# Spectra of a Fourier layer stored in pairs of wavenumbers, with one negation, and GpSimd's scaling held behind VectorE's table copies

## The chip, the cores and the metric

The kernel runs on one core of one Trainium2 chip. The metric is the device time of one execution in microseconds; the figure for the kernel before is the median of three runs.

## The reference

The input x is (32, 16, 256, 256) in f32. Two layers follow each other, each with a skip connection around it:

```python
x = x + conv3x3(groupnorm(x))      # 3x3 kernels mixed from 4 by an attention per sample
x = x + laplace(groupnorm(x))      # 8 groups of 2 channels, no scale, no bias
# laplace:
alpha = fft2(x)                                     # b i o x, per channel
S = einsum('ikpq,oikp,xikq->oxik', residue, A, Bm)  # 16 x 16 channels for each wavenumber
out1 = einsum('biox,oxik->bkox', alpha, S)          # channels mixed per wavenumber
x1 = ifft2(out1).real
# x2: a second term from the poles, a product of small matrices and exponentials
return x1 + x2 / Nx / Ny
```

The phase around the change computes S and `out1` and adds the skip connection in the space of wavenumbers. It works with real cosine and sine parts, so that one complex product is four real ones.

## The kernel before

Four phases run one after another. `statistics_phase` takes means and variances of x. `wave_phase` computes the first layer and the forward transforms for the 32 samples, and stores the coefficients in HBM (`coef`). `mixing_phase` mixes the channels for each wavenumber. `inverse_phase` transforms back and writes the output.

In `mixing_phase` the partitions are 8 rows of wavenumbers y times 16 channels. There are 32 groups g of 8 rows. A group has 4 units u of 32 wavenumbers x, and a unit has two halves x (0 and 1) of 16; U = 4g + u. The values of a group lie in the tiles D, 128 x (32 samples n x 128), in f32; `half_block` picks the 32 columns of a half (16 cosines, then 16 sines of them, as two blocks f of 16). Per unit the engines do this, each in its own order, tied together by semaphores:

- TensorE: `coefficients` of the next unit (96 matmuls, L1432), `products` of half 0 (96 matmuls, L1465, of which six are at L1461 once in a group), `rest` (4 matmuls, L1441), `products` of half 1 (96 matmuls).
- ScalarE: `empty` of the coefficients' high parts out of PSUM into Sc (L1352, 4 operations), `high` for half 0 (L1335), `empty` of their low parts (4 more), `spread` (one copy, L1359), `high` for half 1, `spread`.
- VectorE, per half: `finish` for two blocks f (L1299), `low` for the next unit's half (L1275, L1276, L1278), `spread` (three copies of 32 partitions, L1285, from Sc into the block diagonal SB). After unit 1 `twins` follows, 8 operations that complete the next group's band table bd. Once in a group L1296 corrects one column, and L1309 copies 4 numbers.
- GpSimd, per half: `raw`, the scaling of the half block of D by the standard deviation for the skip connection (L1400), and for the first two units `band` (L1394), a quarter of the next group's band table.

`high` stores a half block, times H_SCALE = 0.25, as f16 in HL; `low` stores what f16 left out of it. `finish` adds psX, times `back_g`, to the scaled half block. The products need the spectra as (cosine, sine) for one matmul and as (minus sine, cosine) for the other, so HL holds three parts one after another: minus sine, cosine, sine. The two operations L1276 and L1278 fill the first, for the high and for the low part. The wait counts tie these: `low` waits for `h_high`, `raw` waits for `h_low`, `finish` for `raw_ok` and `mixed`, the products for `s_spread`, `s_corner` and `h_ok`.

SyncE loads and stores D a half group at a time (2 MB each).

Of the kernel before, what the change touches and what calls it, by code (L numbers as in the profile page):

```python
# [17 lines left out]
B, C, H, W = 32, 16, 256, 256  # L18
# [4 lines left out]
P = 128  # L23
PIX = H * W
# [24 lines left out]
H_SCALE = 0.25  # L49
ALU = mybir.AluOpType  # L50
# [477 lines left out]
def wave_phase(nc, io, keep, const):  # L528


    with ExitStack() as ctx:
# [112 lines left out]
        def _(dve):  # L644
# [32 lines left out]
            def body(n, s, last):  # L677
# [26 lines left out]
                for q, (j0, j1) in enumerate(GROUPS):  # L704
                    rows = min(RO * j1, H) - RO * j0
                    slot = (s + q) % 2
                    dve.wait_ge(half_ok, PAIRS * n + q + 1)
                    if q == 0 and not last:

                        take_values(n + 1)  # L710
                    for h, op in enumerate((ALU.add, ALU.subtract)):
                        ins = dve.tensor_tensor(Y[:, h, :, RO * j0:RO * j0 + rows].rearrange("p o y -> p y o"),  # L712
                                                psV[:, slot, 0, 0:rows * C].rearrange("p (y o) -> p y o", o=C),
                                                halves[:, slot, 0:rows * C].rearrange("p (y o) -> p y o", o=C), op)
                    ins.then_inc(v_emptied, 1)
                    dve.wait_ge(v_emptied, PAIRS * n + 2 + q + 1)
                    for h in range(2):
                        for g in range(NG):
                            ins = dve.bn_stats(st[:, g, h, q], Y[:, h, 2 * g:2 * g + 2, RO * j0:RO * j0 + rows])  # L719
                    if q == NGR // 2:  # L720

                        dve.wait_ge(r_done, n + 1)
                        dve.wait_ge(rr_stored, 16 * n + 16)
                        dve.tensor_scalar(rr[:], psS[:, P:2 * P], 0.5 / PIX, None, ALU.mult).then_inc(rr_ok, 1)
                lk(ins)
                sv = st[:].rearrange("p g h q (e v) -> p (g h) (q e) v", e=2)
                cmv, sqv = (t.rearrange("p g h q -> p (g h) q") for t in (cm, sq))
# [28 lines left out]
                lk(dve.tensor_tensor(sm[:, 6], sm[:, 6], sm[:, 5], ALU.add))  # L756
                lk(dve.tensor_scalar(sm[:, 6], sm[:, 6], 0.5, None, ALU.mult))
                lk(dve.reciprocal(r2[:], sm[:, 6]))
                dve.tensor_scalar(r2[:], r2[:], back, None, ALU.mult).then_inc(scale_ok, 1)
                dve.tensor_copy(keep["std2"][:, bass.ds(n, 1), :], sm[:, 6:7])  # L760
                for g in range(4, NG):
                    take_mean(g - 2)
# [29 lines left out]
            for_samples(dve, body)  # L792
            dve.wait_ge(r_done, B + 1)
            dve.wait_ge(rr_stored, 16 * B + 16)
            dve.tensor_scalar(rr[:], psS[:, P:2 * P], 0.5 / PIX, None, ALU.mult).then_inc(rr_ok, 1)

        @block.gpsimd
        def _(pool):
# [228 lines left out]
def mixing_tables(nc, io, keep, A16, T16, back, lift, stdp, same):  # L1027


    with ExitStack() as ctx:  # L1030
# [28 lines left out]
        def _(dve):  # L1059
# [74 lines left out]
            split(v(T32), most_x[:, 0].rearrange("p (a b o) -> p a b o", a=1, o=1).broadcast_to([P, C, P, 2]), v(T16[:, 0]), v(T16[:, 1]))  # L1134
            link(dve.tensor_tensor(kv[:], keep["std2"][:], c_("keep8").rearrange("p (o g) -> p o g", o=1).broadcast_to([P, B, NG]), ALU.mult))
            link(dve.tensor_reduce(stdp[:], kv[:], AX.X, ALU.add))

        @block.scalar
        def _(act):
# [27 lines left out]
def mixing_phase(nc, io, keep):  # L1167
    with ExitStack() as ctx:
# [6 lines left out]
        mixing_tables(nc, io, keep, A16, T16, back, lift, stdp, same)  # L1175

        D = [sb(f"D{r}", [P, B, P]) for r in range(4)]
        high_low = [sb16(f"HL{r}", [P, 2, 2, 3, HEADS * B]) for r in range(2)]
        Sc = [sb16(f"Sc{r}", [P, 2, 2 * UB, 32]) for r in range(2)]
        SB = [sb16(f"SB{r}", [P, 2, UB, P]) for r in range(2)]  # L1180
        bd = [sb16(f"bd{r}", [P, 2, 2, C, P]) for r in range(2)]
# [14 lines left out]
        def half_block(g, s, u, x):  # L1196

            a = 64 * (u % 2) + 32 * x
            return D[2 * s + u // 2][:, :, a:a + 32]

        def loaded(g, s):
            return 8 * g + 16 - 8 * s
# [35 lines left out]
        def _(dve):  # L1238
# [28 lines left out]
            def low(g, s, u, x):  # L1267

                X = 2 * (NU * g + u) + x
                v = half_block(g, s, u, x).rearrange("p n l -> p l n")  # L1270
                both = lambda part: high_low[x][:, part, :, 1:3].rearrange("p q c n -> p q (c n)")
                turned = lambda part: high_low[x][:, part, :, 0]
                sine = lambda part: high_low[x][:, part, :, 2]
                dve.wait_ge(h_high, X + 1)
                dve.scalar_tensor_tensor(out=both(1), in0=v, scalar=H_SCALE, in1=both(0), op0=ALU.mult, op1=ALU.subtract).then_inc(h_low, 1)  # L1275
                dve.tensor_scalar(turned(0), sine(0), -1.0, None, ALU.mult)  # L1276
                dve.wait_ge(h_low, X + 1)
                dve.tensor_scalar(turned(1), sine(1), -1.0, None, ALU.mult).then_inc(h_ok, 1)  # L1278

            def spread(U, u, x):  # L1280

# [44 lines left out]
        @block.scalar  # L1326
        def _(act):

            def high(g, s, u, x):

                X = 2 * (NU * g + u) + x
                if u % 2 == 0 and x == 0:
                    act.wait_ge(d_in[2 * s + u // 2], loaded(g, s))
                act.wait_ge(mixed, 4 * (NU * g + u) + 2 * x + 2)
                act.activation(high_low[x][:, 0, :, 1:3].rearrange("p q c n -> p q (c n)"), half_block(g, s, u, x).rearrange("p n l -> p l n"), ACT.Identity,  # L1335
                               scale=H_SCALE).then_inc(h_high, 1)

            def columns(u, f, part):

                m0 = 16 * (f // 2) + 8 * (f % 2)  # L1340
                return Sc[u % 2][:, part, :, m0:m0 + 8]

            def empty(U, u, part):

                for f in range(4):
                    if part == 0:
                        if f == 0:
                            act.wait_ge(s_spread, 2 * U + 2)
                        act.wait_ge(s_filled, 4 + 4 * U + f + 1)
                    else:  # L1350
                        act.wait_ge(s_rest, 4 * U + f + 1)
                    ins = act.activation(columns(u, f, part), psG[:, f].rearrange("p (k n) -> p n k", k=8), ACT.Identity)  # L1352
                    ins.then_inc((s_high, s_low)[part], 1)

            def spread(U, u, x):

                act.wait_ge(s_low, 4 + 4 * U + 4)
                act.wait_ge(mixed, 4 * U + 2 * x + 2)
                act.activation(SB[x][96:P, :, :, 96:P], Sc[u % 2][96:P, :, UB * x:UB * (x + 1), :], ACT.Identity).then_inc(s_corner, 1)  # L1359

            act.wait_ge(cleared, 3)
            high(0, 0, 0, 0)
            high(0, 0, 0, 1)
            for part in range(2):
                empty(0, 0, part)
            for x in range(2):
                spread(0, 0, x)

            def body(g, s, last):
                for u in range(NU):  # L1370
                    U = NU * g + u
                    if last and u == NU - 1:
                        continue
                    nxt = (g, s, u + 1) if u < NU - 1 else (g + 1, 1 - s, 0)
                    empty(U + 1, u + 1, 0)
                    high(*nxt, 0)
                    empty(U + 1, u + 1, 1)
                    spread(U + 1, u + 1, 0)
                    high(*nxt, 1)
                    spread(U + 1, u + 1, 1)  # L1380

            for_samples(act, body)

        @block.gpsimd
        def _(pool):
# [9 lines left out]

            def raw(g, s, u, x):

                pool.wait_ge(h_low, 2 * (NU * g + u) + x + 1)
                v = half_block(g, s, u, x)
                pool.tensor_tensor(v, v, stdp[:].rearrange("p (n o) -> p n o", o=1).broadcast_to([P, B, 32]), ALU.mult).then_inc(raw_ok, 1)  # L1400

# [16 lines left out]
        def _(pe):  # L1418
# [25 lines left out]
            def products(g, s, u, x):  # L1444

                U = NU * g + u
                pe.wait_ge(s_spread, 4 + 2 * U + x + 1)
                pe.wait_ge(s_corner, 2 * U + x + 1)
                pe.wait_ge(h_ok, 2 * U + x + 1)
                hl, S = high_low[x], SB[x]  # L1450
                for f in (2 * x, 2 * x + 1):
                    pe.wait_ge(out_ok, 4 * U + f + 1)
                    acc = psX[:, f].rearrange("p (c b n) -> p c b n", c=2, b=HEADS)
                    moving = [hl[:, r, f % 2].rearrange("p c (b n) -> p c b n", n=B) for r in range(2)]
                    for b in range(HEADS):
                        terms = ((0, 0), (0, 1), (1, 0))
                        if u == 0 and x == 0 and f == 0 and b == 0:

                            for q in range(2):
                                for t, (p, r) in enumerate(terms):  # L1460
                                    pe.matmul(acc[:, q, 0], S[:, p, q], moving[r][:, 1 + q, 0], start=(t == 0), stop=(t == 2))  # L1461
                            continue
                        for q in range(2):
                            for t, (p, r) in enumerate(terms):
                                mm = pe.matmul(acc[:, :, b], S[:, p, 2 * (HEADS * (f % 2) + b) + q], moving[r][:, 1 - q:3 - q, b],  # L1465
                                               start=(q + t == 0), stop=(q + t == 3))
                    mm.then_inc(mixed, 1)

# [282 lines left out]
```

## Time and profile before

| | |
|---|---|
| median of 3 runs | 7898.61 us (7896.03 to 7911.0) |
| profiled execution, its own time | 7912.89 us |
| its span | 7910.2 us |
| mean granted clock of TensorE | 0.913 |
| mixing phase, first to last L1299 | 4023.8 to 6223.1 us |

The profile comes from one execution. It gives for each engine when each instruction began and how long it took, and from the semaphores which engine released a waiting one. A group of rows by line gives busy time, mean duration and idle time ahead of it. A matmul's row holds its own latency too, so the distance between starts tells the rate.

### The profile page before, as it was taken

How to read it: one execution, taken by the hardware profiler on the slowest of the kernel's cores; microseconds unless marked ns; L12 is line 12 of the kernel's file. 1: busy time of each engine (PE TensorE's matmuls, PEld its weight loads, DVE VectorE, ACT ScalarE, POOL GpSimd, SP SyncE). 2: the span in 40 equal slices, each digit the busy share in tenths (PEclk: the TensorE clock that was granted, in tenths of full speed). 3: DMA queues.
4: the chain of work that ended last, by engine and by line, in shares of the span. 5: the costliest groups of instructions: out<-in, count | busy, mean ns of one | idle time of the engine just before them, and what ended most of it. 6: DMA issues, size and time to landing. Idle time of an engine off the chain costs nothing. (4 is left out here: it accounts for less than half of the span.)

```text
span 7910.2 us, 207487 instructions
## 1 busy us (share of the span) xinstructions
PE 6266.3 (79%) x84432; PEld 5313.3 (67%) x84432; DVE 6051.0 (76%) x12809; ACT 3653.4 (46%) x4761; POOL 1746.4 (22%) x675
## 2 busy tenths in 40 slices
PE   0028888888888888889068888888888499999999
PEld 0027777777777777778046666666666388888888
DVE  8957777777777777777999999999999755555555
ACT  0024444444444444444056666676667433333333
POOL 4612212222222222221033333333333100000000
PEclk9989999999999999999578888888888699999999
DMA  8845555555555555553023323323323356666665
GB/s 344 333 71 99 99 96 101 102 101 101 98 96 97 91 97 98 102 102 73 22 98 130 127 111 130 130 108 130 129 111 128 100 155 171 170 170 170 170 170 149
DMA packets 925195, 1004.85 MB, mean 127 GB/s; under 512 B 65070, under 2 KB 903342, under 8 KB 903470
## 3 DMA queue, kind: packets, MB, share of 16 engines
q1 hardware_dynamic: 924334, 992.40, 47.4%
q8 instruction: 658, 10.78, 0.6%
q14 instruction: 203, 1.66, 0.1%
HBM read 587.44 MB, written 404.82 MB: 125 GB/s over the span
## 5 line engine op out<-in xcount | busy, mean ns | idle before, releaser
L1465 PEld LDWEIGHTS psX<-HL,SB 128*128 128x128 f16 x24384 | 967.6, 111 | 492.8 <-issue 360.1
L844 PE MATMUL psV<-ws,X 128*128 128x96 f16 x24768 | 1107.7, 209 | 234.9 <-issue 121.8
L844 PEld LDWEIGHTS psV<-ws,X 128*128 128x128 f16 x24768 | 1096.9, 100 | 244.5 <-issue 127.7
L803 POOL TENSOR_TENSOR X<-raw_x,X 128x2048 f16<-128x2048 f32 x192 | 683.2, 3559 | 2518.0 <-ACT raw_x L922 2518.0
L1465 PE MATMUL psX<-HL,SB 128*128 128x64 f16 x24384 | 994.3, 213 | 268.9 <-DVE SB L1285 221.3
L1285 DVE COPY SB<-Sc 32x2048 f16<-32x2048 f16 x768 | 1047.9, 1364 | 8.6 <-ACT Sc L1352 1.6
L934 ACT ACTIVATE halves<-psV 128x480 f32<-128x480 f32 (+2 forms) x544 | 312.2, 574 | 1293.5 <-PE psV L844 842.2
L1400 POOL TENSOR_TENSOR D<-D,stdp 128x1024 f32<-128x1024 f32 x256 | 562.0, 2195 | 1373.8 <-DVE HL L1275 1373.8
L1335 ACT ACTIVATE HL<-D 128x1024 f16<-128x1024 f32 x256 | 518.0, 2024 | 734.5 <-PE psX L1465 598.5
L859 PE MATMUL psV<-const,U 128*128 128x128 f32 x4096 | 551.0, 297 | 142.1 <-DVE U L712 118.7
L859 PEld LDWEIGHTS psV<-const,U 128*128 128x128 f32 x4096 | 534.0, 212 | 182.5 <-DVE U L712 123.2
L1676 PEld LDWEIGHTS psB<-inv,Zr 128*128 128x128 f32 x4096 | 618.2, 191 | 52.6
L1617 DVE SCALAR_TENSOR_TENSOR O<-psB,bt,hb 128x256 f32<-128x256 f32 x512 | 247.7, 484 | 513.9 <-ACT hb L1644 513.9
L1676 PE MATMUL psB<-inv,Zr 128*128 128x128 f32 x4096 | 622.1, 274 | 0.0
L1674 PE MATMUL psB<-Tm,E 128*128 128x256 f32 x2048 | 611.7, 380 | 0.0
L881 PEld LDWEIGHTS psC<-tab_y,U 128*128 128x128 f32 x4096 | 485.0, 193 | 187.0 <-ACT U L958 180.0
L1432 PE MATMUL psG<-T,bd 128*128 128x64 f16 x12288 | 419.8, 199 | 225.1 <-DVE bd L1263 144.8
L719 DVE BATCH_NORM_STATS2 st<-U 128x6 f32<-128x60 f32 (+1 forms) x4608 | 577.1, 204 | 9.9
L1352 ACT ACTIVATE Sc<-psG 128x512 f16<-128x512 f32 x1024 | 533.8, 594 | 77.0 <-PE psG L1432 73.2
L1432 PEld LDWEIGHTS psG<-T,bd 128*128 128x128 f16 x12288 | 404.4, 102 | 231.8 <-issue 230.5
L881 PE MATMUL psC<-tab_y,U 128*128 128x128 f32 x4096 | 520.7, 281 | 47.9 <-ACT U L958 47.8
L712 DVE TENSOR_TENSOR U<-psV,halves 128x480 f32<-128x480 f32 (+1 forms) x576 | 507.7, 964 | 53.2 <-ACT halves L934 53.0
(278 smaller groups left out, 10296.3 us busy)
## 6 DMA issues: line engine op xcount, KB each, us to landing
raw_x<-in_x SPq DMA_DIRECT2D x1248, 128.0 KB, 5.0
x_in<-in_x SPq DMA_DIRECT2D x32, 4096.0 KB, 12.4
coef<-U SPq DMA_DIRECT2D x128, 1024.0 KB, 8.9
D<-coef SPq DMA_DIRECT2D x64, 2048.0 KB, 12.8
coef<-D SPq DMA_DIRECT2D x64, 2048.0 KB, 8.1
G<-coef SPq DMA_DIRECT2D x128, 1024.0 KB, 10.6
out<-O SPq DMA_DIRECT2D x128, 1024.0 KB, 4.5
raw_x<-in_x SPq DMA_DIRECT2D x160, 48.0 KB, 1.8
```

The lines of the kernel that those rows point to most:

```text
L719: ins = dve.bn_stats(st[:, g, h, q], Y[:, h, 2 * g:2 * g + 2, RO * j0:RO * j0 + rows])
L803: pool.tensor_tensor(Xs[1][:, j0:j1, 1:W + 1], raw_x[:, c % 2, 0:j1 - j0], Xs[0][:, j0:j1, 1:W + 1], ALU.subtract).then_inc(normed, 1)
L844: mm = pe.matmul(out[:, (j - j0) * NO:(j - j0 + 1) * NO], Xs[xr][:, j, h * P + dx:h * P + dx + P], ws[wr][:, dx], start=(t + dx == 0), sto ...
L859: mm = pe.matmul(psV[:, (s + q) % 2, yh, a:a + P], Y[:, half, 2 * g + i, yh * P:(yh + 1) * P], dft_x[:, half], start=True, stop=True)
L881: mm = pe.matmul(psC[:, f % 2, 256 * i + P * tx:256 * i + P * (tx + 1)], Cc[:, t, 2 * g + i, tx * P:(tx + 1) * P], tab_y[:, t, 2 * g + i], ...
L1285: ins = dve.tensor_copy(SB[x][32 * a:32 * a + 32, :, :, 32 * a:32 * a + 32], Sc[u % 2][32 * a:32 * a + 32, :, UB * x:UB * (x + 1), :])
L1352: ins = act.activation(columns(u, f, part), psG[:, f].rearrange("p (k n) -> p n k", k=8), ACT.Identity)
L1400: pool.tensor_tensor(v, v, stdp[:].rearrange("p (n o) -> p n o", o=1).broadcast_to([P, B, 32]), ALU.mult).then_inc(raw_ok, 1)
L1432: mm = pe.matmul(psG[:, f, 64 * k:64 * k + 64], bd[s][:, b, f // 2, kk], T16[:, x, at:at + 64], start=(k + t == 0), stop=(k == 7 and t == ...
L1465: mm = pe.matmul(acc[:, :, b], S[:, p, 2 * (HEADS * (f % 2) + b) + q], moving[r][:, 1 - q:3 - q, b], start=(q + t == 0), stop=(q + t == 3))
L1674: pe.matmul(out, E1[:, i, P * h:P * h + P], Tm[:, i], start=True, stop=False)
L1676: mm = pe.matmul(out[:, P * t:P * t + P], Zr[:, i % 4, t, P * h:P * h + P], inv[:, 1, t], start=False, stop=(t == 1))
```

## The change

The spectra in HL are stored in pairs of neighbouring wavenumbers: (pair k, sample n, which of the pair e), so that `high` and `low` read D two neighbouring f32 columns at a time. The products read one wavenumber of all samples, so their moving operand now steps over every second f16 element. The parts (cosine, sine) lie in one half of HL, and minus sine in the other; one operation negates the sines of the high and the low part together. H_SCALE goes out of `high` and `low`: `r2`, the scale of the stored coefficients, has it already, and `rr` and `stdp` are divided by it. The low part becomes a plain subtraction. `raw` on GpSimd waits for `s_spread`, which VectorE raises when the three copies of the half are through, where it waited for `h_low`.

```diff
-                        dve.tensor_scalar(rr[:], psS[:, P:2 * P], 0.5 / PIX, None, ALU.mult).then_inc(rr_ok, 1)
+                        dve.tensor_scalar(rr[:], psS[:, P:2 * P], 0.5 / (PIX * H_SCALE), None, ALU.mult).then_inc(rr_ok, 1)
...
-                dve.tensor_scalar(r2[:], r2[:], back, None, ALU.mult).then_inc(scale_ok, 1)
+                dve.tensor_scalar(r2[:], r2[:], back, H_SCALE, ALU.mult, ALU.mult).then_inc(scale_ok, 1)
...
+            link(dve.tensor_scalar(stdp[:], stdp[:], 1.0 / H_SCALE, None, ALU.mult))
...
-        high_low = [sb16(f"HL{r}", [P, 2, 2, 3, HEADS * B]) for r in range(2)]
+        high_low = [sb16(f"HL{r}", [P, 2, 2, 2, 2, HEADS * B]) for r in range(2)]
...
+        def spectrum(g, s, u, x):
+
+            return half_block(g, s, u, x).rearrange("p n (k e) -> p k n e", e=2)
+
+        def pairs(t):
+
+            return t.rearrange("p q c m -> p (q c m)").rearrange("p (k n e) -> p k n e", n=B, e=2)
...
             def low(g, s, u, x):
 
                 X = 2 * (NU * g + u) + x
-                v = half_block(g, s, u, x).rearrange("p n l -> p l n")
-                both = lambda part: high_low[x][:, part, :, 1:3].rearrange("p q c n -> p q (c n)")
-                turned = lambda part: high_low[x][:, part, :, 0]
-                sine = lambda part: high_low[x][:, part, :, 2]
+                hl = high_low[x]
                 dve.wait_ge(h_high, X + 1)
-                dve.scalar_tensor_tensor(out=both(1), in0=v, scalar=H_SCALE, in1=both(0), op0=ALU.mult, op1=ALU.subtract).then_inc(h_low, 1)
-                dve.tensor_scalar(turned(0), sine(0), -1.0, None, ALU.mult)
+                dve.tensor_tensor(pairs(hl[:, 1, 1]), spectrum(g, s, u, x), pairs(hl[:, 0, 1]), ALU.subtract).then_inc(h_low, 1)
                 dve.wait_ge(h_low, X + 1)
-                dve.tensor_scalar(turned(1), sine(1), -1.0, None, ALU.mult).then_inc(h_ok, 1)
+                dve.tensor_scalar(hl[:, :, 0, :, 0], hl[:, :, 1, :, 1], -1.0, None, ALU.mult).then_inc(h_ok, 1)
...
-                act.activation(high_low[x][:, 0, :, 1:3].rearrange("p q c n -> p q (c n)"), half_block(g, s, u, x).rearrange("p n l -> p l n"), ACT.Identity,
-                               scale=H_SCALE).then_inc(h_high, 1)
+                act.activation(pairs(high_low[x][:, 0, 1]), spectrum(g, s, u, x), ACT.Identity).then_inc(h_high, 1)
...
-                pool.wait_ge(h_low, 2 * (NU * g + u) + x + 1)
+                pool.wait_ge(s_spread, 4 + 2 * (NU * g + u) + x + 1)
...
-                    moving = [hl[:, r, f % 2].rearrange("p c (b n) -> p c b n", n=B) for r in range(2)]
+                    moving = [(hl[:, r, 1, f % 2], hl[:, r, :, f % 2, 0]) for r in range(2)]
+                    column = lambda m, b: m.rearrange("p c (k n e) -> p c k n e", n=B, e=2)[:, :, b // 2, :, b % 2]
...
-                                mm = pe.matmul(acc[:, :, b], S[:, p, 2 * (HEADS * (f % 2) + b) + q], moving[r][:, 1 - q:3 - q, b],
+                                mm = pe.matmul(acc[:, :, b], S[:, p, 2 * (HEADS * (f % 2) + b) + q], column(moving[r][q], b),
```

## Rows read from the trace of the kernel before

**Rows 1.** The page: busy time by engine, and VectorE's busy tenths in 40 slices.

```profile
PE 6266.3 (79%) x84432; PEld 5313.3 (67%) x84432; DVE 6051.0 (76%) x12809; ACT 3653.4 (46%) x4761; POOL 1746.4 (22%) x675
...
DVE  8957777777777777777999999999999755555555
```

**Rows 2.** Mixing phase by stretch: length, busy by engine, granted clock, DMA share, GB/s.

```profile
4020.00:6190.00 2170.00, 1788.09 (x36641) 1372.86 (x36639) 2106.32 (x2319) 1500.02 (x1511) 818.41 (x372) 0.83 0.31 121
```

**Rows 3.** Groups by line, 4020 to 6190: count, busy us, mean ns, idle before it.

```profile
L1285 DVE COPY SB<-Sc 32x2048 f16<-32x2048 f16 x755 | 1032.2, 1367 | 6.9
...
L1465 PE MATMUL psX<-HL,SB 128*128 128x64 f16 x23924 | 975.3, 212 | 261.5 <-DVE SB L1285 213.9 <-issue 30.9 <-ACT SB L1359 16.5
...
L1352 ACT ACTIVATE Sc<-psG 128x512 f16<-128x512 f32 x1008 | 524.9, 594 | 67.8 <-PE psG L1432 65.0
...
L1335 ACT ACTIVATE HL<-D 128x1024 f16<-128x1024 f32 x251 | 508.3, 2025 | 595.2 <-PE psX L1465 594.2
...
L1275 DVE SCALAR_TENSOR_TENSOR HL<-D,HL 128x1024 f16<-128x1024 f32 x250 | 484.7, 1939 | 16.5 <-ACT HL L1335 16.5
...
L1359 ACT ACTIVATE SB<-Sc 32x2048 f16<-32x2048 f16 x252 | 480.4, 1906 | 7.0
...
L1299 DVE SCALAR_TENSOR_TENSOR D<-psX,back_g,D 128x512 f32<-128x512 f32 x502 | 354.7, 747 | 17.6 <-PE psX L1465 10.4
```

**Rows 4.** Line L1296, once per group: durations, first and last start.

```profile
L1296 DVE TENSOR_SCALAR psX<-psX,lift x32: 292/293/294, 4023.5 to 6173.9; 128x64 f32<-128x64 f32 x32
```

**Rows 5.** Timeline of VectorE, 5068 to 5104: start us, length us, operation.

```profile
5077.40 1.41 DVE L1299 SCALAR_TENSOR_TENSOR D<-psX,back_g,D 128x512 f32<-128x512 f32 x2
5078.73 1.92 DVE L1275 SCALAR_TENSOR_TENSOR HL<-D,HL 128x1024 f16<-128x1024 f32 x1
...
5080.76 0.28 DVE L1278 TENSOR_SCALAR HL<-HL 128x512 f16<-128x512 f16 x1
5080.96 5.44 DVE L1285 COPY SB<-Sc 32x2048 f16<-32x2048 f16 x3
5086.43 1.41 DVE L1299 SCALAR_TENSOR_TENSOR D<-psX,back_g,D 128x512 f32<-128x512 f32 x2
...
5093.80 1.41 DVE L1299 SCALAR_TENSOR_TENSOR D<-psX,back_g,D 128x512 f32<-128x512 f32 x2
...
5101.24 0.29 DVE L1257 TENSOR_SCALAR bd<-bd 128x512 f16<-128x512 f16 x1
...
5102.86 1.41 DVE L1299 SCALAR_TENSOR_TENSOR D<-psX,back_g,D 128x512 f32<-128x512 f32 x2
```

**Rows 6.** Timeline of all engines, 5000 to 5036.

```profile
4999.30 3.59 PE L1441 MATMUL psG<-Sc,minus_ident 128*128 128x512 f16 x4
...
5002.72 2.98 PE L1465 MATMUL psX<-HL,SB 128*128 128x64 f16 x96
...
5010.61 1.97 DVE L1275 SCALAR_TENSOR_TENSOR HL<-D,HL 128x1024 f16<-128x1024 f32 x1
...
5012.66 1.91 POOL L1400 TENSOR_TENSOR D<-D,stdp 128x1024 f32<-128x1024 f32 x1 [4.65 <-DVE HL L1275]
...
5014.52 1.99 POOL L1394 TENSOR_TENSOR bd<-A,same 128x1024 f16<-128x1024 f16 x1
...
5023.77 2.07 DVE L1285 COPY SB<-Sc 32x2048 f16<-32x2048 f16 x3
```

**Rows 7.** Timeline of the wave phase, 812 to 826.

```profile
812.19 3.96 POOL L803 TENSOR_TENSOR X<-raw_x,X 128x2048 f16<-128x2048 f32 x1 [26.61 <-ACT raw_x L922]
...
812.63 1.29 DVE L692 TENSOR_TENSOR U<-psV,halves 128x512 f32<-128x512 f32 x2 [2.20 <-ACT halves L934]
...
813.84 2.34 DVE L702 TENSOR_SCALAR U<-U,sm 128x2 f32<-128x2 f32 x1
...
818.94 0.35 DVE L702 TENSOR_SCALAR U<-U,sm 128x2 f32<-128x2 f32 x2
...
825.71 0.46 DVE L675 TENSOR_TENSOR ws<-wb,ws 128x288 f16<-128x288 f32 x1
```

**Rows 8.** Timeline of TensorE in the inverse phase, 6300 to 6340.

```profile
6325.13 2.84 PE L1664 MATMUL psA<-inv,G 128*128 128x128 f32 x24
```

More of the change, by code:

```diff
@@ L794, in _ @@
             dve.wait_ge(rr_stored, 16 * B + 16)
-            dve.tensor_scalar(rr[:], psS[:, P:2 * P], 0.5 / PIX, None, ALU.mult).then_inc(rr_ok, 1)
+            dve.tensor_scalar(rr[:], psS[:, P:2 * P], 0.5 / (PIX * H_SCALE), None, ALU.mult).then_inc(rr_ok, 1)
         @block.gpsimd
@@ L1460, in products @@
                                 for t, (p, r) in enumerate(terms):
-                                    pe.matmul(acc[:, q, 0], S[:, p, q], moving[r][:, 1 + q, 0], start=(t == 0), stop=(t == 2))
+                                    pe.matmul(acc[:, q, 0], S[:, p, q], column(moving[r][0], 0)[:, q], start=(t == 0), stop=(t == 2))
                             continue
```

## The prediction

> **What bounds the kernel now.** I read the page first. Over the span TensorE and VectorE are both about four fifths busy, and VectorE's digits read 9 in slices 19 to 30 [rows 1]. Those slices are the mixing phase, the only one that the change edits beyond a few operands. A table by stretch settles who bounds it: from 4020 to 6190 us VectorE works 2106.32 of 2170 us (97%), TensorE 1788.09 at a granted clock of 0.83, ScalarE 1500, GpSimd 818 [rows 2]. The groups by line say on what: the three band copies of L1285 are the dearest (755 x 1367 ns), then the low part of L1275 (250 x 1939 ns) and the two finishing operations of L1299 [rows 3]. Here VectorE hardly waits (16.5 and 17.6 us in all before those two), and TensorE waits for its copies (213.9 us).
>
> The phase is 32 groups g of 4 units u of 2 halves x. Line L1296 runs once per group: (6173.9 - 4023.5) / 31 = 69.37 us a group [rows 4].
>
> The timeline of VectorE shows the two kinds of half [rows 5]. From 5077.40 to 5086.43 (9.03 us) GpSimd has a band table to build as well, in 4 halves of 8; from 5086.43 to 5093.80 (7.37 us) it has not. The work on VectorE is the same, but the three copies take 5.44 and 3.79 us, and undisturbed 2.07 us [rows 6]. What holds them is GpSimd: its scaling (L1400) starts 0.08 us after L1275 ends, and the copies move only once it, and the band table behind it, give way. So a half of today is, without band, two finishes 1.33 + L1275 1.85 + 0.08 + scaling 2.0 (1.91 to 2.09) + copies 2.07 = 7.3 (seen: 7.37); with band it is 1.33 + 1.85 + 0.08 + 2.0 + one copy 0.62 + band 2.0 + two copies 1.45 = 9.3 (seen: 9.03). Both negations disappear in the wait for GpSimd. I take this sum as tested and apply it to the change.
>
> **The change, part by part.**
>
> *Spectra in pairs.* L1275 and ScalarE's L1335 read D with a jump of 512 bytes between elements: 1.94 and 2.03 us for 1024 elements [rows 3]. Afterwards they read two neighbours, then jump. No row shows pairs. Upper bound: nothing gained, 1.85 us from start to start. Lower bound: the rate without jumps, from two plain two-input operations, 512 elements in 0.68 (0.61 start to start, two in 1.29) and 288 in 0.46 [rows 7]: 0.22 / 224 = 1.0 ns an element, so 0.61 + 0.53 = 1.14 us. I take 1.14, since L1299 with runs of 16 elements already runs at that rate (two in 1.41). The Trainium skill (Vector Engine (DVE) Microarchitecture Reference, 5.2) says that a port keeps its full rate when consecutive elements come in runs of two adjacent 4-byte words on an 8-byte boundary; by it this is 1.14 us. ScalarE's copy goes from 2.03 to between 1.05 (half of 1.91 for 2048, plus 0.1) and 2.03: its unit (8 x 0.59 for L1352, two spectra, 2 x 1.91 for L1359) is then 10.6 to 12.6 us; the forecast's unit is 14.0, so nothing follows from it.
>
> *One negation.* Two of 512 elements become one of 1024. 512 cost 0.20 us from start to start, 2048 cost 0.62: 0.34 for 1024, and it now waits for the subtraction just ahead of it, for which I allow 0.1. I take 0.45 (0.34, no wait, to 0.6).
>
> *GpSimd's scaling held until the copies are through.* It now starts 0.08 us after the copies end and runs beside the next two finishes (1.33 us). Who waits for it? L1299 waits for raw_ok, but for a half that lies two halves later: over 5 us of room. The band tables behind it on GpSimd's queue come later by some 4 us, and the twins that need them are half a group away. Next on VectorE is the subtraction, with both inputs in SBUF. Is it held by GpSimd? The rows give both ends: with a GpSimd operation running, two L692 with one input in PSUM take 1.29 us as always, and a tiny L702 wholly in SBUF takes 2.34, where two of them take 0.35 without it [rows 7]. L702 and the copies are fast forms that draw more than one stream from SBUF (2048 elements in 0.62 us is 3.3 a ns; L692 does 1.0). The subtraction draws two streams from SBUF as well, so I put it nearest to them: it is held. Then subtraction, negation, copies, scaling and band table can't overlap, and only the finishes are free:
> - with band: 0.08 + 2.0 + 1.14 + 2.0 + 0.45 + 2.07 = 7.74 us
> - without: 0.08 + 2.0 + 1.14 + 0.45 + 2.07 = 5.74 us
>
> The Trainium skill (SBUF — State Buffer, section on the two separate sides) speaks against this change in just this place: an operation of VectorE with two SBUF inputs contends with GpSimd for a shared pair of ports, and one of the two blocks fully. No row here shows it for two inputs; by it the halves are the two above, without it 6.6 and 5.0 us.
>
> *TensorE as a limit.* Its unit is three blocks of 96 matmuls at 29 ns (2.98 us with the 0.19 us tail; 2.80 to the next) and the rest, 3.42 us [rows 6]: 11.8 us, 5.9 a half, 47.3 a group. Per group VectorE needs 4 x 7.74 + 4 x 5.74 + twins 1.62 [rows 5] + 0.5 for L1296 (0.29) [rows 4] and the small copy L1309 = 56.0. VectorE with GpSimd stays the bound, TensorE waits less and should keep its higher clock more of the time.
>
> *The moving operand.* The products now take columns 4 bytes apart, not 2. No row shows that for f16. From below: contiguous, 29 ns for 64 columns. From above: L1441 reads 64 bytes apart and takes 0.86 us for 512 columns [rows 6], 1.67 ns a column, 107 ns for 64. Between them: f32 columns are 4 bytes apart too, and 24 L1664 take 2.84 us, 112 ns for 128 [rows 8], 0.87 ns a column, but a f32 product may owe that to passes. A step of 4 bytes is nearest to the contiguous row, and I take 29 ns.
>
> *The rest.* H_SCALE moves into r2, rr and stdp: one operation of 32 elements more. Loads and stores keep their order, and the DMA share is 0.31 [rows 2]; at 56 us a group it is 0.38. The last phase isn't touched.
>
> **Sum.** 69.37 - 56.0 = 13.4 us a group, 428 us over 32. The profiled execution took 7912.89 us, which gives 7485; the median of the runs is 14 us lower: 7471. That is my prediction, **7470 us**; its own range is 7390 to 7560 (the sum of today errs by 0.3 us in a banded half, 36 us over all).
>
> **Rivals.**
> - *The subtraction isn't held.* Halves of 6.6 and, as TensorE now bounds those without band, 5.9: With band 0.08 + 2.0 + 2.0 + 0.45 + 2.07 = 6.6. 4 x 6.6 + 4 x 5.9 + 2.1 = 52, and about 51 if the halves without band make up for a part: 18.4 x 32 = 589 less, 7310 us. For it: L692 isn't held. Against: it reads only one stream from SBUF.
> - *Pairs bring no speed.* Subtraction 1.85: 0.7 us a half, 61.7 a group, 7650 us. No pair is in the trace, which speaks for it; the runs of L1299 speak against it.
> - *The moving operand slows at 4 bytes* as in the f32 row: 54 to 56 ns, blocks of 5.2 to 5.4 us, unit 2.80 + 3.42 + 10.4 to 10.8 = 16.6 to 17.0, 66.5 to 68 a group: TensorE is the bound, 7800 to 7860 us. VectorE's gain is lost here.
> - *GpSimd's scaling holds the finishes too*, so the wait only moves: 9.1 and 7.1 us, 66.7 a group, 7815 us. Against it stands L692 with the same operands.
> - *Slower:* each column of the moving operand costs a fetch of its own, as in L1441: 107 ns, unit 6.2 + 20.5 = 26.8, 107 a group, 9100 us. It decides from (69.37 - 24.9) / 768 = 57.9 ns a product matmul on; for it, the f32 row is at 56, against it, 64 bytes is far from 4.
>
> **Chances.** Forecast 0.42, not held 0.23, pairs without speed 0.08, moving at half rate 0.16, finishes held 0.04, slower by the operand 0.07. From 7280 to 7835 us lie the first three, the fifth and half of the fourth: 0.85. Measurement can't tell less than 0.2% (16 us) from no change. Faster: 0.77 + 0.12 = 0.89; same 0.03 (the half rate at its upper end); slower 0.08.
>
> **What would show it.** L1285's mean falls from 1367 to about 690 ns, L1275 to about 1.2 us where GpSimd is idle and to more where it isn't (with its median near 1.2 throughout, the "not held" rival is right); one negation of 0.4 us, or 2 us where the band table runs; L1400's wait is now for SB L1285; L1296 recurs every 56 us; L1335 is near 1.1 us; 96 matmuls of L1465 still take 2.98 us. If they take 5.2 us at full granted clock, or L1299 grows past 0.75 us, my forecast is wrong.

## The result and the profile after

The changed kernel takes 7565.87 us (median of 4 runs, 7557.49 to 7580.09), the kernel before 7904.81 us in the same comparison: ratio 0.9572, 95% interval 0.955 to 0.9593. That is 339 us less where 428 were forecast. The time lies 6 us above the forecast's own range (7390 to 7560), and inside the wider stretch (7280 to 7835) over which the prediction added up its chances. The profiled execution took 7568.5 us.

The page after, busy time by engine and VectorE's tenths, answers to [rows 1]:

```profile
PE 6157.3 (81%) x84432; PEld 5236.3 (69%) x84432; DVE 5538.7 (73%) x12554; ACT 3463.2 (46%) x4761; POOL 1700.3 (22%) x675
...
DVE  8957777777777777777798988889889555555555
```

The mixing phase as a stretch, the columns of [rows 2]:

```profile
4020.00:5870.00 1850.00, 1693.93 (x37018) 1306.61 (x37016) 1624.36 (x2088) 1325.74 (x1524) 788.16 (x379) 0.87 0.37 144
```

VectorE fell from 97% to 88% of the stretch, TensorE rose from 82% to 92%. TensorE is now the busier of the two. The groups by line of that stretch (beside [rows 3]):

```profile
L1470 PE MATMUL psX<-HL,SB 128*128 128x64 f16 x24171 | 905.6, 204 | 20.0 <-issue 10.5 <-DVE SB L1290 7.4 <-ACT SB L1363 0.9
...
L1290 DVE COPY SB<-Sc 32x2048 f16<-32x2048 f16 x763 | 522.8, 685 | 36.0 <-ACT Sc L1356 28.8
L1404 POOL TENSOR_TENSOR D<-D,stdp 128x1024 f32<-128x1024 f32 x255 | 490.6, 1924 | 1075.3 <-DVE SB L1290 1075.3
...
L1281 DVE TENSOR_TENSOR HL<-D,HL 128x1024 f16<-128x1024 f32 x253 | 443.9, 1754 | 18.5 <-ACT HL L1340 18.1
...
L1340 ACT ACTIVATE HL<-D 128x1024 f16<-128x1024 f32 x253 | 285.5, 1128 | 307.1 <-PE psX L1470 307.1
L1283 DVE TENSOR_SCALAR HL<-HL 128x1024 f16<-128x1024 f16 x253 | 213.0, 842 | 8.7
```

The copies (L1290) run undisturbed, 685 ns for 1367. TensorE, which waited 213.9 us for them ahead of the products, waits 7.4. The subtraction (L1281) has a mean of 1754 ns, well above its shortest (1205 ns).

L1301, once a group, answers to [rows 4]; the lines after it say for whom VectorE waited there:

```profile
L1301 DVE TENSOR_SCALAR psX<-psX,lift x32: 292/293/294, 4026.1 to 5836.1; 128x64 f32<-128x64 f32 x32
its engine sat idle before it (us, times) until:
  PE psX L1470: 123.6, 14
```

(5836.1 - 4026.1) / 31 = 58.39 us a group, for 69.37 before and 56.0 in the forecast: 2.4 x 32 = 76 of the 89 us that are missing. And the wait is new in its form: 14 times, about 8.8 us each. By the starts of L1301, groups of 54 to 56 us (54.8 on the mean) alternate with groups of 62 to 64 us; one of the long ones takes only 59.5.

The timeline, all engines, 5000 to 5062, beside [rows 5, 6]:

```profile
5000.98 2.96 PE L1436 MATMUL psG<-T,bd 128*128 128x64 f16 x96
...
5001.50 1.41 DVE L1304 SCALAR_TENSOR_TENSOR D<-psX,back_g,D 128x512 f32<-128x512 f32 x2
5001.55 1.91 POOL L1404 TENSOR_TENSOR D<-D,stdp 128x1024 f32<-128x1024 f32 x1 [6.34 <-DVE SB L1290]
...
5002.82 1.72 DVE L1281 TENSOR_TENSOR HL<-D,HL 128x1024 f16<-128x1024 f32 x1
5003.78 3.01 PE L1470 MATMUL psX<-HL,SB 128*128 128x64 f16 x96
...
5004.92 2.07 DVE L1290 COPY SB<-Sc 32x2048 f16<-32x2048 f16 x3
5006.63 3.59 PE L1445 MATMUL psG<-Sc,minus_ident 128*128 128x512 f16 x4
...
5007.02 1.41 DVE L1304 SCALAR_TENSOR_TENSOR D<-psX,back_g,D 128x512 f32<-128x512 f32 x2
...
5010.04 4.54 PE L1470 MATMUL psX<-HL,SB 128*128 128x64 f16 x96
...
5014.42 2.96 PE L1436 MATMUL psG<-T,bd 128*128 128x64 f16 x96
...
5022.41 1.94 POOL L1398 TENSOR_TENSOR bd<-A,same 128x1024 f16<-128x1024 f16 x1
5022.45 2.98 DVE L1281 TENSOR_TENSOR HL<-D,HL 128x1024 f16<-128x1024 f32 x1
...
5027.83 2.96 PE L1436 MATMUL psG<-T,bd 128*128 128x64 f16 x96
5027.91 1.41 DVE L1304 SCALAR_TENSOR_TENSOR D<-psX,back_g,D 128x512 f32<-128x512 f32 x2
...
5029.82 2.92 POOL L1398 TENSOR_TENSOR bd<-A,same 128x1024 f16<-128x1024 f16 x1
...
5030.98 2.04 DVE L1283 TENSOR_SCALAR HL<-HL 128x1024 f16<-128x1024 f16 x1
...
5035.05 1.41 DVE L1304 SCALAR_TENSOR_TENSOR D<-psX,back_g,D 128x512 f32<-128x512 f32 x2
...
5036.89 3.03 PE L1470 MATMUL psX<-HL,SB 128*128 128x64 f16 x96
...
5039.76 2.96 PE L1436 MATMUL psG<-T,bd 128*128 128x64 f16 x96
...
5047.91 2.00 DVE L1268 COPY bd<-bd 128x512 f16<-128x512 f16 x1
...
5052.36 1.21 DVE L1281 TENSOR_TENSOR HL<-D,HL 128x1024 f16<-128x1024 f32 x1
...
5053.60 0.43 DVE L1283 TENSOR_SCALAR HL<-HL 128x1024 f16<-128x1024 f16 x1
```

Four things are to be seen.
- A half without band takes 5.52 us (5001.50 to 5007.02), one with band 7.14 (5027.91 to 5035.05).
- The subtraction takes 1.21 us when GpSimd is idle. At 5002.82 GpSimd's scaling runs until 5003.46 and the subtraction ends 1.08 us after that. At 5022.45 the band table began 0.04 us earlier, ends at 5024.35, and the subtraction ends at 5025.43, again 1.08 after. So it is held.
- The products cost nearly what they did: 96 in 3.01 us for 2.98.
- TensorE's unit comes in two lengths. From 5000.98 to 5014.42 it is 13.44 us, which would be 53.8 a group, and the block behind L1445 takes 4.54 us. From 5027.83 to 5039.76 it is 11.93 us, near the forecast's 11.8, and that block takes 3.03 us. In the whole phase 91 of 127 such blocks take over 3.5 us.

The granted clock of three stretches of the changed kernel (L1445; the block behind it; the first matmuls behind a wait of TensorE of 6.7 us), columns as in [rows 2]:

```profile
5006.60:5010.00 3.40, 3.40 (x11) 0.47 (x8) 3.37 (x4) 2.76 (x4) 1.91 (x1) 1.00 0.00 0
5010.00:5014.40 4.40, 4.40 (x97) 4.36 (x96) 3.28 (x6) 2.50 (x2) 1.28 (x1) 0.61 0.02 4
...
5078.00:5082.00 4.00, 4.00 (x76) 4.00 (x77) 0.00 (x0) 1.79 (x3) 0.16 (x1) 0.50 0.52 221
```

Behind the four slow matmuls of L1445 the clock is at half (0.5, 1.2 GHz) for most of the next block, though TensorE counts as busy all the time. This is so behind most L1445, not behind all: the block at 5036.89 follows the same four matmuls at full clock. No run takes L1445 out, so that its slow matmuls are the cause is not shown. Behind a real wait the clock is at half too.

The wait itself, all engines, 4240 to 4262, TensorE and SyncE:

```profile
4241.78 4.54 PE L1470 MATMUL psX<-HL,SB 128*128 128x64 f16 x96
...
4247.32 0.35 SPq L1232 DMA_DIRECT2D coef<-D  x1
4247.87 0.34 SPq L1240 DMA_DIRECT2D D<-coef  x1
4249.26 1.19 PE L1436 MATMUL psG<-T,bd 128*128 128x64 f16 x19 [2.94 <-issue]
4255.89 4.04 PE L1436 MATMUL psG<-T,bd 128*128 128x64 f16 x77 [5.44 <-issue]
```

and the same place in the kernel before, 4282 to 4300:

```profile
4290.63 1.19 PE L1432 MATMUL psG<-T,bd 128*128 128x64 f16 x19 [3.19 <-issue]
4293.11 0.35 SPq L1223 DMA_DIRECT2D coef<-D  x1
4293.66 0.34 SPq L1231 DMA_DIRECT2D D<-coef  x1
4293.84 3.79 PE L1432 MATMUL psG<-T,bd 128*128 128x64 f16 x77 [2.02 <-issue]
```

TensorE waits twice with "issue", for nothing that another engine does: ahead of a block of 96 and, after 19 matmuls, in the middle of it. It happens every second group, where the loop jumps back. The packets of the instruction queue (16 KB each) tell the rest. Counted from the end of TensorE's last matmul before the jump, one begins 0 to 0.8 us on, and the next 3.2 to 4.3 us on before the change, but 7.2 to 8.4 us on after it. In between lie the store and the load of 2 MB each, which SyncE issues 1.0 to 2.3 us on. VectorE used to be late, and SyncE issued them 4.6 to 8.1 us on; now VectorE finishes the last block soon enough for the transfers to start ahead of the second packet. One of the 14 jumps differs, and it is the group of 59.5 us: there SyncE issues 2.7 and 3.2 us on, the packet comes at 3.8, and the second wait is 1.76 us.

### The profile page after: what moved, and what is told of

The parts are those of the page before. It is cut to its first block and busy times, and to the rows that moved or that the text cites. A ratio compares the mean times of both kernels' runs of the same rounds, so it can differ in the third digit from the quotient of the medians.

```text
span 7566.5 us, 207232 instructions
## 1 busy us (share of the span) xinstructions
PE 6157.3 (81%) x84432; PEld 5236.3 (69%) x84432; DVE 5538.7 (73%) x12554; ACT 3463.2 (46%) x4761; POOL 1700.3 (22%) x675
## 5 line engine op out<-in xcount | busy, mean ns | idle before, releaser
L1470 PEld LDWEIGHTS psX<-HL,SB 128*128 128x128 f16 x24384 | 895.6, 105 | 215.9 <-issue 207.6
L1470 PE MATMUL psX<-HL,SB 128*128 128x64 f16 x24384 | 913.5, 204 | 22.1 <-issue 10.5
L1404 POOL TENSOR_TENSOR D<-D,stdp 128x1024 f32<-128x1024 f32 x256 | 492.6, 1924 | 1079.9 <-DVE SB L1290 1079.9
L1356 ACT ACTIVATE Sc<-psG 128x512 f16<-128x512 f32 x1024 | 573.5, 598 | 220.2 <-PE psG L1436 136.1
L1290 DVE COPY SB<-Sc 32x2048 f16<-32x2048 f16 x768 | 526.2, 685 | 42.0 <-ACT Sc L1356 34.9
L872 PE MATMUL psC<-U,const 128*128 128x512 f32 x1024 | 495.5, 601 | 66.5 <-ACT Eb L960 53.7
```

What stands on the lines that cost most here:

```text
L1290: ins = dve.tensor_copy(SB[x][32 * a:32 * a + 32, :, :, 32 * a:32 * a + 32], Sc[u % 2][32 * a:32 * a + 32, :, UB * x:UB * (x + 1), :])
```

## The experiments

All ratios are to the kernel before, run beside them. The changed kernel's is 0.9572 (0.955 to 0.9593).

**1. The layout alone**

```diff
-                pool.wait_ge(s_spread, 4 + 2 * (NU * g + u) + x + 1)
+                pool.wait_ge(h_low, 2 * (NU * g + u) + x + 1)
```

> The changed kernel with GpSimd's scaling waiting for the subtraction (h_low) again, as before the change: the layout, the one negation and the moved factor alone. By the sum of the prediction a half without band table is finishes 1.33 + subtraction 1.14 + 0.08 + scaling 2.0 + copies 2.07 = 6.6 us, with one 1.33 + 1.14 + 0.08 + 2.0 + one copy 0.62 + band 2.0 + two copies 1.45 = 8.6; a group is 4 x 6.6 + 4 x 8.6 + 2.1 = 62.9 us and the time about 7715 us (the copies keep a mean near 1370 ns). Rival: the later scaling only moves a wait and the layout brings all the gain; then this is as fast as the changed kernel, 7550 to 7600 us.

Measured: 7729.09 us, ratio 0.9764 (0.9749 to 0.9779); 63.7 us a group. Its copies, from the groups by line, 4100 to 5800:

```profile
L1290 DVE COPY SB<-Sc 32x2048 f16<-32x2048 f16 x641 | 966.3, 1507 | 16.1 <-ACT Sc L1356 10.3
```

The layout brings 187 us, within 14 us of the sum, and the copies stay held. The rival falls.

**2. The wait alone**

```diff
# in the kernel before
-                pool.wait_ge(h_low, 2 * (NU * g + u) + x + 1)
+                pool.wait_ge(s_spread, 4 + 2 * (NU * g + u) + x + 1)
```

> The kernel before with one line changed: GpSimd's scaling waits for the three copies (s_spread). If the two-input operation L1275 is held by a GpSimd operation that reads SBUF, a half without band is 0.08 + 2.0 + 1.85 + 0.4 + 2.07 = 6.4 us, with one 8.4, a group 61.3 us and the time about 7665 us; L1275 shows 2.5 to 3.8 us where GpSimd is running and 1.94 where not. If it isn't held, the group is about 58 us, 7550 us, and L1275 stays at 1.94 us throughout. Rival: the wait itself brings nothing, 7905 us.

Measured: 7657.44 us, ratio 0.9678 (0.9663 to 0.9693); 61.2 us a group. Groups by line, 4100 to 5800:

```profile
L1275 DVE SCALAR_TENSOR_TENSOR HL<-D,HL 128x1024 f16<-128x1024 f32 x222 | 524.4, 2362 | 38.4 <-ACT HL L1335 37.7
L1285 DVE COPY SB<-Sc 32x2048 f16<-32x2048 f16 x663 | 451.2, 681 | 6.1
```

259 us, and 8 us from the sum. Held work has moved from the copies (681 ns) to L1275 (2362 ns for 1939, up to 3669): the wait for GpSimd hasn't gone, but it now starts under the finishes. The single edits bring 187 and 259 us, 446 in all, and together 339. Of these 107 us some 37 are in the sums already (6.5 and 8.1 us a group singly, 13.4 together); the others are lost where something else takes over.

**3. SyncE's transfers later**

```diff
-                    sp.wait_ge(out_ok, 4 + 16 * g + 8 * h + 8)
+                    sp.wait_ge(out_ok, 4 + 16 * g + 8 * h + 8 + (1 if h == 1 and not last else 0))
```

> The changed kernel; SyncE's store and load at the end of each group wait for one more finished block, so that they start some 8 us later. Theory: after the jump back at the loop's end, every second group, TensorE waits for its instructions, 3.1 us and then 5.5 to 6.5 us, and the second wait is long because the 4 MB of store and load go first; before the change they started after it, and it was 2.2 us. Then the second wait falls to about 2.2 us, 15 x 3.9 = 58 us less, about 7508 us. Rival: the second wait has nothing to do with the transfers; 7566 us, or more because the next data come later.

Measured: 7533.32 us, ratio 0.953 (0.9514 to 0.9546), 57.2 us a group. (The jumps are 14, not 15: behind the last pass there is none.) The wait after the jump, all engines, 4225 to 4250:

```profile
4233.39 1.19 PE L1436 MATMUL psG<-T,bd 128*128 128x64 f16 x19 [3.11 <-issue]
4236.44 4.11 PE L1436 MATMUL psG<-T,bd 128*128 128x64 f16 x77 [1.85 <-issue]
...
4243.21 0.35 SPq L1232 DMA_DIRECT2D coef<-D  x1
```

The transfers now start behind it and the second wait is 1.85 us for 5.44 (1.6 to 2.4 at all 14 jumps); the second packet begins 3.4 to 4.1 us after the last matmul. So the transfers do delay the second packet. The gain, 33 us, is smaller than 58, and its interval ends just below that of the changed kernel. TensorE's idle times of more than 0.3 us inside a block, 5 to 20 us after a group's L1301, grew from 15 with 13 us to 35 with 60 us. That the moved transfers delay instructions there fits, but no run separates it.

**4. Four groups in the loop body**

```diff
+def for_groups(eng, body):
+
+    with eng.Fori(0, NGRP - 7, 4) as it:
+        for k in range(4):
+            body(it + k, k % 2, False)
+    for k in range(4):
+        body(NGRP - 4 + k, k % 2, k == 3)
...
-            for_samples(pe, body)
+            for_groups(pe, body)
```

(likewise on the other engines; SyncE's test for the last load names group 30.)

> The changed kernel with four groups in the loop body of the mixing phase where it has two, on all engines: 7 jumps back where there are 15. If the wait of 8 to 9 us belongs to the jump, 8 of them fall away: 64 us less, about 7502 us, and three of four groups take 54.6 us and the fourth 62.7. Rival: the wait belongs to the amount of code that TensorE goes through (instruction fetch at its rate limit); then every second group still takes 62.7 us and the time stays at 7566 us.

Measured: 7494.24 us, ratio 0.9473 (0.9455 to 0.9492). 8 jumps fewer (6 for 14) bring 72 us, 9.0 each. Three groups of 53.7 to 55.1 us, then one of 62 to 63: the wait belongs to the jump.

**5. GpSimd's scaling nearly taken out**

```diff
+                v = v[:, :, 0:2]
-                pool.tensor_tensor(v, v, stdp[:].rearrange("p (n o) -> p n o", o=1).broadcast_to([P, B, 32]), ALU.mult).then_inc(raw_ok, 1)
+                pool.tensor_tensor(v, v, stdp[:].rearrange("p (n o) -> p n o", o=1).broadcast_to([P, B, 2]), ALU.mult).then_inc(raw_ok, 1)
```

> The changed kernel; GpSimd's scaling takes 2 of the 32 columns of each half block (about 0.3 us for 1.92), so the output lacks that scaling elsewhere. The subtraction then finds GpSimd idle or at a band table: L1281 at 1.21 us in the halves without one. VectorE's halves would be 5.0 us without band and about 6.1 with one, 46.5 us a group. Theory: TensorE is already nearly the bound of the changed kernel, with blocks of 2.83, 2.85, 3.42 and 4.35 us (the last at a lower clock) = 13.45 us a unit and 53.8 us a group against 54.6 seen; then the groups without a jump shrink to 53.8 at best and the time is 7530 to 7560 us. Rival: VectorE held by GpSimd is the bound, as the prediction has it; then a group falls to 50 us or less and the time to 7420 us or less.

(The kernel leaves out the scaling of the other 30 columns.)

Measured: 7544.72 us, ratio 0.9543 (0.9517 to 0.9568): no difference from the changed kernel that the runs can tell. Groups of 50 to 55 us alternate with 61 to 65. VectorE's lighter halves bring nothing as long as TensorE stays as it is.

**6. Both loop edits**

> Both of the last two edits: four groups in the loop body, and SyncE's transfers at a group's end one finished block later. If both act on the wait after the jump, the seven that are left cost about 4 us less each: 7494 - 28 = 7466 us. If the later transfers act on every group (the next data late), the time rises above 7494 us.

Measured: 7514.35 us, ratio 0.9496 (0.9473 to 0.9518), no better than edit 4 alone and perhaps worse. The second wait is short here too (1.6 to 2.1 us), but 5 to 20 us after a group's L1301 the idle times inside blocks sum to 73 us for 7 in the loop of four. What SyncE's delay gives at six jumps it seems to take in all groups. The expectation's first branch falls.

**7. Runs of four**

```diff
-            return half_block(g, s, u, x).rearrange("p n (k e) -> p k n e", e=2)
+            return half_block(g, s, u, x).rearrange("p n (k e) -> p k n e", e=4)
...
-                    column = lambda m, b: m.rearrange("p c (k n e) -> p c k n e", n=B, e=2)[:, :, b // 2, :, b % 2]
+                    column = lambda m, b: m.rearrange("p c (k n e) -> p c k n e", n=B, e=4)[:, :, b // 4, :, b % 4]
```

(likewise in `pairs`.)

> The changed kernel with runs of four wavenumbers in place of pairs: D is read in runs of 16 bytes, the moving operand of the products steps by 8 bytes. If a fetch of the moving operand brings at least 16 bytes every 1.67 ns (the rate of L1445's 64-byte steps, and pairs are nearly free: 29.7 ns a matmul for 29.1), 8 bytes leave two columns per fetch: 53 ns, a unit of 2.83 + 3.42 + 2 x 5.15 = 16.5 us, and about 7820 us. If steps below 64 bytes are free, 29 ns and 7566 us. In both cases the subtraction stays at 1.2 us where it isn't held.

Measured: 8130.94 us, ratio 1.0284 (1.0257 to 1.0311), slower than the kernel before. TensorE's timeline, 5000 to 5020:

```profile
5005.97 5.94 PE L1470 MATMUL psX<-HL,SB 128*128 128x64 f16 x96
5011.73 2.98 PE L1436 MATMUL psG<-T,bd 128*128 128x64 f16 x96
```

60 ns a matmul at either clock level, for 29.7 with pairs and 29.1 contiguous (means of the starts in blocks at full clock). So a step of 8 bytes does cost, and the branch in which it is free falls. The price is above the 53 ns of the sum, so how much one fetch brings stays open. The time is 310 us above the sum: the groups without a jump take 70.8 us for 66, and those with one 11 us more. Of the two lengths of run that were tried, pairs are nearly free and fours are not.

**8. Two negations again**

```diff
+                dve.tensor_scalar(hl[:, 0, 0, :, 0], hl[:, 0, 1, :, 1], -1.0, None, ALU.mult)
                 dve.wait_ge(h_low, X + 1)
-                dve.tensor_scalar(hl[:, :, 0, :, 0], hl[:, :, 1, :, 1], -1.0, None, ALU.mult).then_inc(h_ok, 1)
+                dve.tensor_scalar(hl[:, 1, 0, :, 0], hl[:, 1, 1, :, 1], -1.0, None, ALU.mult).then_inc(h_ok, 1)
```

> The changed kernel with the negation in two operations again, one before and one after the wait for the low part: on the layout in pairs. Work on VectorE grows by one start (0.20 - 0.14 = 0.06 us) but the wait for the subtraction lies beside the first: no half differs by more than 0.1 us and the time is 7550 to 7590 us. Rival: with two operations GpSimd's band table can slip in between them, which adds up to 0.4 us to the halves with a band, 7615 us.

Measured: 7551.12 us, ratio 0.9549 (0.9522 to 0.9576). The runs show no difference between one negation and two.

**9 and 10. Fewer products, alone and with little scaling**

```diff
-                            for t, (p, r) in enumerate(terms):
+                            for t, (p, r) in enumerate(terms[:2]):
                                 mm = pe.matmul(acc[:, :, b], S[:, p, 2 * (HEADS * (f % 2) + b) + q], column(moving[r][q], b),
-                                               start=(q + t == 0), stop=(q + t == 3))
+                                               start=(q + t == 0), stop=(q + t == 2))
```

> The changed kernel with two of the three terms of the products (the table's low part times the spectra's high part is left out, so the output lacks that correction): 64 matmuls a block for 96, TensorE's blocks 2.83, 1.9, 3.42 and 2.9 us, 11.1 us a unit and 44 us a group. Theory: in the changed kernel two bounds lie nearly level, TensorE at 53.8 us a group and VectorE held by GpSimd at about 53 (the sum of the halves' shortest times); then lightening TensorE alone brings 1 to 2 us a group and perhaps a few us of each of 14 jumps: 7480 to 7530 us. Rival: TensorE alone bounds; then up to 9 us a group go, 7280 us.

Measured: 7496.10 us, ratio 0.9481 (0.9465 to 0.9498).

> Both at once: two of three terms on TensorE, and GpSimd's scaling of 2 of 32 columns. If two bounds lie level, each edit alone brings little (little_raw brought 21 us) and both together much: VectorE needs 46.5 us a group, TensorE 44, so 48 us a group without a jump, about 7350 us. If something third bounds (ScalarE, the transfers), it stays near 7500 us.

Measured: 7281.09 us, ratio 0.9208 (0.9192 to 0.9224). L1301 in the two, for the time of a group:

```profile
L1301 DVE TENSOR_SCALAR psX<-psX,lift x32: 292/293/294, 4036.5 to 5769.2; 128x64 f32<-128x64 f32 x32
```

```profile
L1301 DVE TENSOR_SCALAR psX<-psX,lift x32: 292/293/294, 4014.4 to 5538.3; 128x64 f32<-128x64 f32 x32
```

55.9 and 49.2 us. Lighter GpSimd alone brings 21 us, lighter TensorE alone 70, and both 285: three times their sum. So two bounds lie nearly level in the changed kernel, TensorE at its mixed clock, and VectorE held by GpSimd.

**11. Eight groups in the loop body**

```diff
-    with eng.Fori(0, NGRP - 7, 4) as it:
-        for k in range(4):
+    with eng.Fori(0, NGRP - 15, 8) as it:
+        for k in range(8):
```

(edit 4 with eight, and a tail of eight.)

> The changed kernel with eight groups in the loop body: 2 jumps back where the changed kernel has 14 and the loop of four has 6. At 8.5 us a jump (unroll4: 8 jumps fewer brought 72 us) about 7460 us. Rival: a longer body brings waits of its own for instructions; then no better than 7494 us.

Measured: 7454.70 us (7443.8 to 7461.2), ratio 0.9427 (0.9413 to 0.9441), the fastest version here that leaves nothing out, 111 us below the changed kernel. L1301, here line L1310:

```profile
L1310 DVE TENSOR_SCALAR psX<-psX,lift x32: 292/293/294, 4026.7 to 5712.5; 128x64 f32<-128x64 f32 x32
```

54.4 us a group; the two at the jumps take 59.8 and 63.6, the last 51.9, and all others 53.5 to 55.8. 12 jumps fewer brought 9.3 us each. Two stretches of about one group, the columns of [rows 2]:

```profile
4134.00:4188.00 54.00, 50.43 (x1170) 37.43 (x1169) 52.96 (x68) 42.17 (x50) 26.17 (x13) 0.97 0.41 159
...
4242.00:4296.00 54.00, 53.95 (x1170) 41.97 (x1169) 52.59 (x67) 41.71 (x49) 24.91 (x13) 0.87 0.41 158
```

VectorE is busy for 97 to 98% of both, while TensorE's share moves with its granted clock. So here, without jumps, VectorE sets the pace at about 53.7 us a group, and TensorE comes level with it where the clock is low.

## Why the prediction was right in its direction and short in its size

- *The bound before* and *the way GpSimd holds the copies*: right. Edits 1 and 2 came out 14 and 8 us from sums made in the same way.
- *Pairs and one negation*: subtraction and negation together take 1.58 us to the start of the copies (5052.36 to 5053.94) for 1.14 + 0.45 in the sum. L1340 takes 1.13 us for 2.03. Right; edit 8 shows that the negation by itself is worth nothing.
- *The subtraction is held*: right, and the rival "isn't held" falls, by 1.72 and 2.98 us for 1.21, and by edit 2. This is also what the Trainium skill says (SBUF — State Buffer, section on the two separate sides) of operations with two SBUF inputs, and the trace agrees.
- *Halves of 7.74 and 5.74 us*: 7.14 and 5.52. GpSimd takes 1.91 and 1.94 us for 2.0, and in the halves with band the negation mostly lies inside the wait for the band table. Against that, the first copy of the twins (L1268) is held for 2.00 us, because GpSimd's scaling now starts just there; the sum had 1.62 us for the twins, and their half is 3.3 us longer than its neighbours without band. The halves together were priced 3.3 us a group too high and the twins 1.7 too low, so VectorE's group comes to about 54.4 us by these rows for 56.0. Edit 11 shows 53.7.
- *The moving operand*: right, 29.7 ns a matmul for 29.
- *TensorE as a limit*: this step failed. The prediction has 11.8 us a unit, "47.3 a group", and that TensorE "should keep its higher clock more of the time". A unit takes 13.4 us where the block behind L1445 runs mostly at half clock (4.54 us for 3.03, in 91 of 127), and 11.9 otherwise; at 13.4 throughout a group is 53.8. The rows of the kernel before had mixed clocks too (0.83 in [rows 2]), and the prediction took TensorE's price from blocks at full clock. Edits 5, 9 and 10 show that this is a bound. Taken alone it costs nothing against the forecast, since 53.8 is below 56.0.
- *The jump*: missing altogether. Both waits stood in the trace of before, 3.19 and 2.02 us with "issue". VectorE's backlog hid a part of them. Ahead of L1296 in the kernel before, VectorE waited for TensorE's products 11 times, 17.9 us in all (its view has `PE psX L1465: 17.9, 11`), and 10.4 and 16.5 us in all at the two operations behind it ([rows 3]; L1299 and L1275). That is about 3 us a jump, which the prediction read as "hardly waits". With VectorE no longer behind, the waits are exposed, and with VectorE faster the transfers come first and make the second one 5.44 us. 14 jumps cost some 9 us each (edits 4 and 11), about 125 us. Without them the time would be some 7440 us. The Trainium skill (Runtime: NRT & Kernel Launch, section on instruction fetch mechanics) says that instructions come in blocks of 16 KB, and that a taken branch out of the fetched window must wait for its target. The packets in the trace are of 16 KB and agree. That data transfers ahead of the second block lengthen the second wait from about 2 to over 5 us is what edit 3 shows.

The miss is the sum of two errors of opposite sign. The groups without a jump take 54.8 us on the mean, 1.2 less than forecast, and the 14 with a jump take 7.9 us more than those. That the first error is so small is in part luck: VectorE was priced too high at 56.0, and TensorE, priced at 47.3, in truth bounds beside it.

## What to carry to other kernels

A stall that costs nothing because another engine is the bound still has to be priced before that engine is made faster: list the waits of the next engine, those with "issue" above all, and take its speed at the clock it really had. If GpSimd holds VectorE, start GpSimd's work where VectorE's next operations read PSUM, as edit 2 did for 259 us. And a long loop body with few jumps is worth trying as soon as TensorE is near the bound.

## What the runs showed of the hardware

- A jump back in the loop costs TensorE 2.7 to 3.4 us of waiting and then, after 19 matmuls, another 1.6 to 2.6 us until the next 16 KB of instructions are there (kernel before). With 4 MB of transfers issued in between, the second wait is 5.2 to 6.8 us (13 of 14 jumps of the changed kernel). Behind it the granted clock was 0.50.
- Behind four matmuls that read a moving operand in steps of 64 bytes (0.86 us each, with TensorE busy throughout) the next block of 96 ran mostly at half clock, 4.54 us for 3.03, in 91 of 127 cases. Why it didn't in the others is open.
- A f16 moving operand in steps of 2, 4 and 8 bytes took 29.1, 29.7 and 60 ns for 64 columns at full clock (kernel before, changed kernel, edit 7), and 53, 53 and 60 ns at half clock.
- A half-block subtraction with both inputs in SBUF waited for a running GpSimd operation to its end and ended 1.08 us after it (changed kernel, 5002.82 and 5022.45); undisturbed it took 1.21 us.
